# Attention exponentials and expert rows transposed by DMA instead of TensorE, with four score banks and new instruction orders

## The edit

The 128x128 blocks of exponentials are laid side by side in one tile of four buffers (`pp`), and one DMA transpose per unit (`turn_p`) puts them into `pt`; the TensorE transposes and VectorE copies go. The two PSUM banks that held them become score banks three and four. The expert rows are transposed by two DMA transposes per expert straight from the table in HBM; only their last columns are still loaded as they are. The image values are stored in blocks of three heads, with one row for each head and zeros elsewhere (written by a broadcast store at the start), so that a unit's 48 rows come by one load into each half of the partitions; their tile has one buffer instead of two. The first expert weights are loaded at the first step of the loop rather than near its end. The order of each engine's list in a step, and in the last steps, is new.

```diff
-    vimg_d = nc.dram_tensor("vimg_d", (NI * IT, 2, H * (DH + 1)), F16, kind="Internal").ap()
+    vimg_d = nc.dram_tensor("vimg_d", (NI * IT * 3, 2 * H * (DH + 1)), F16, kind="Internal").ap()
...
+                sp.wait_ge(c_zv, 1)
+                sp.dma_start(vimg_d.rearrange("(p a) n -> p a n", p=P), zv[:, :].unsqueeze(1).broadcast_to((P, NI * IT * 3 // P, 2 * H * (DH + 1)))).then_inc(zvd, 16)
...
-        vi = sb("vi", [P, 2, 2, 2, 4, 3, DH + 1], F16, att)
+        vi = sb("vi", [P, 2, 2, 4, 3, DH + 1], F16, att)
...
-        ph = sb("ph", [P, 2, 3, P], F16, att)
-        pl = sb("pl", [P, 2, 3, P], F16, att)
-        pi = sb("pi", [P, 2, 2, 4, IT], F16, att)
-        pt = sb("pt", [P, 2, 7, P], F16, att)
+        pp = sb("pp", [P, NPB, 7, P], F16, att)
+        ph, pl = pp[:, :, 0:3, :], pp[:, :, 3:6, :]
+        pi = pp[:, :, 6, :].rearrange("p n (t m) -> p n t m", t=2)[:, :, :, 0:3 * IT].rearrange("p n t (c r) -> p n t r c", r=3)
+        pt = sb("pt", [P, NPB, 7, P], F16, att)
...
+        sbank = sps + [b[:, :].bitcast(F32) for b in ptp]
...
-            def transpose_p(off, u):
-                p = s - off
-                if not live(p):
-                    return
-                bank = ptp[u % 2]
-                wait(pe, "pll", 8 * p + u + 1)
-                wait(pe, "ptv", 8 * p + u - 1)
-                for r in range(3):
-                    pe.transpose(bank[:, r * P:(r + 1) * P], ph[:, u % 2, r, :], ident[:, :])
-                    mm = pe.transpose(bank[:, (3 + r) * P:(4 + r) * P], pl[:, u % 2, r, :], ident[:, :])
...
-            def evac(off, u):
...
-                v.tensor_copy(pt[:, u % 2, 0:n, :], ptp[u % 2][:, 0:n * P].rearrange("p (n c) -> p n c", n=n)).then_inc(S["ptv"], 1)
...
+            def turn_p(off, u):
+                p = s - off
+                if not live(p):
+                    return
+                n = 7 if isb(p) else 6
+                wait(sp, "pll", 8 * p + u + 1)
+                if isb(p):
+                    wait(sp, "pli", 8 * (p - 2) + u + 1)
+                wait(sp, "pvd", 8 * p + u + 1 - NPB)
+                sp.dma_start(pt[:, u % NPB, 0:n, :], pp[:, u % NPB, 0:n, :].rearrange("p n c -> p (n c)"),
+                             transpose=True).then_inc(S[f"ptt{u % NPB}"], 16)
...
-            def load_vi(off):
-                p, q = s - off, (par + off) % 2
+            def load_vi(off, j):
+                p = s - off
...
-                for j in range(2):
-                    src = vimg_d[bass.ds((2 * (p - 2) + j) * IT, IT)].rearrange("k z (g r d) -> k z g r d", g=4, r=3)
-                    for r in range(3):
-                        for t in range(2):
-                            p0 = 64 * t + 16 * r
-                            sp.dma_start(vi[p0:p0 + 16, q, j, :, :, r, :].rearrange("k z g d -> k (z g) d"),
-                                         src[:, :, :, r, :].rearrange("k z g d -> k (z g) d")).then_inc(S["vil"], 16)
+                wait(sp, "pvd", 8 * (p - 1) + 4 * j + 4)
+                r0 = 3 * (2 * (p - 2) + j) * IT
+                for t in range(2):
+                    sp.dma_start(vi[64 * t:64 * t + 48, j, :, :, :, :].rearrange("k z g r d -> k (z g r d)"),
+                                 vimg_d[r0:r0 + 3 * IT]).then_inc(S[f"vil{j}"], 16)
...
+            if s < TAIL:
+                turn_p(2, 5)
+                load_h(-1)
+                turn_p(2, 6)
+                turn_p(2, 7)
+                load_vi(1, 0)
+                load_res(2)
+                store_h(3)
+                store_v(1)
+                turn_p(1, 0)
+                turn_p(1, 1)
+                turn_p(1, 2)
+                turn_a(2, 0)
+                turn_p(1, 3)
+                turn_a(2, 1)
+                load_vi(1, 1)
+                turn_p(1, 4)
...
+                for hf in range(2):
+                    wait(sp, f"xtd{hf}", 16 * n)
+                    r0 = n * CAP + hf * HALF
+                    sp.dma_start(xgt[:, place, :, hf * HALF:(hf + 1) * HALF], xg_d[r0:r0 + HALF, 0:D].bitcast(F16),
+                                 transpose=True).then_inc(S[f"xtd{hf}"], 16)
...
-                        mm = pe.transpose(o, xg[0:BLK[b], 1 - par, b, c * DH:(c + 1) * DH].bitcast(F16), ident[0:BLK[b], 0:BLK[b]])
...
-                    i = v.tensor_copy(xgt[:, 1 - par, :, b * P:b * P + BLK[b]],
-                                      xtb[q % 2][:, (b % 2) * 3 * P:((b % 2) * 3 + 3) * P].rearrange("p (c n) -> p c n", c=3)[:, :, 0:BLK[b]])
```

More of the change, by code:

```diff
@@ L63 @@
 NQ = 12
+NPB = 4
 def head_of(pos):
@@ L151, in build @@
         him = sb("him", [P, 4, D], F32, early)
+        zv = sb("zv", [P, 2 * H * (DH + 1)], F16, early)
         c_set = sem("c_set")
+        c_zv = sem("c_zv")
+        zvd = sem("zvd")
         ld_x = sem("ld_x")
@@ L663, in live, with turns @@
             return 0 <= p < NPAIR
+        def turns(p, u):
+            return 8 // NPB * p + u // NPB + 1
         def unit(u):
@@ L717, in scores @@
                         wait(pe, "kic", 2 * (p - 2) + 2)
-                wait(pe, "exd", 8 * p + 2 * d)
+                wait(pe, "exd", 8 * p + 2 * d - 2)
                 lo = 0 if isb(p) else IT
@@ L755, in pv @@
                 j, g = unit(u)
-                wait(pe, "ptv", 8 * p + u + 1)
+                wait(pe, f"ptt{u % NPB}", 16 * turns(p, u))
                 if u % 2 == 0:
@@ L760, in pv @@
                     wait(pe, "pjl", 10 * p + 7 + u // 2)
-                if u == 0:
-                    if isb(p):
-                        wait(pe, "vil", 16 * 12 * (p - 1))
+                if g == 0 and isb(p):
+                    wait(pe, f"vil{j}", 16 * 2 * (p - 1))
                 z = u % 2 * 195
@@ L844, in step_pe @@
             if s < TAIL:
-                scores(1, 0)
+                merge(3, 1)
+                transpose_x(0)
+                item(1, 9)
+                pv(2, 4)
+                pv(2, 5)
                 item(0, 0)
                 item(0, 1)
-                pv(2, 5)
-                transpose_p(2, 6)
-                transpose_p(2, 7)
+                scores(1, 2)
+                count(4)
                 item(0, 2)
-                scores(1, 1)
                 pv(2, 6)
-                transpose_r(3)
@@ L855, in step_pe @@
                 pv(2, 7)
                 item(0, 3)
+                scores(1, 3)
+                transpose_r(3)
                 item(0, 4)
+                pv(1, 0)
+                item(0, 5)
+                pv(1, 1)
+                scores(0, 0)
                 router(3)
[L859 to L862, removed]
                 item(0, 6)
-                pv(1, 0)
+                pv(1, 2)
                 merge(2, 0)
-                pv(1, 1)
@@ L903, in rowmax @@
                 lo = 0 if isb(p) else IT
-                v.tensor_reduce(nm[:, u % 2, :], sps[u % 2][:, 0:3 * SEQ].rearrange("p (r c) -> p r c", r=3)[:, :, lo:SEQ],
+                v.tensor_reduce(nm[:, u % 2, :], sbank[u % 4][:, 0:3 * SEQ].rearrange("p (r c) -> p r c", r=3)[:, :, lo:SEQ],
                                 X, ALU.max, negate=True).then_inc(S["mxd"], 1)
-            def evac(off, u):
[L908 to L913, removed]
-                v.tensor_copy(pt[:, u % 2, 0:n, :], ptp[u % 2][:, 0:n * P].rearrange("p (n c) -> p n c", n=n)).then_inc(S["ptv"], 1)
             def inv(off, b):
@@ L1264, in step_dve @@
             if s < TAIL:
-                low(1, 9)
-                norm_h(3)
+                start_at(4)
+                place_img(6, 4)
+                top_at(4)
+                inv(2, 1)
+                rowmax(1, 1)
+                chosen(4)
+                total(4)
+                one_hot(4)
+                norm(2, 1)
+                low(1, 7)
+                low(1, 8)
+                rowmax(1, 2)
+                residual(3)
+                stats2(3)
+                inv_total(4)
@@ new lines, in step_dve @@
+                rowmax(1, 3)
+                aggr2(3)
+                low(1, 9)
+                keep_k(1)
+                var_h(3)
+                stats(-1)
+                inv(2, 2)
+                shares(4)
+                marks(4)
+                norm(2, 2)
+                aggr(-1)
+                low(0, 0)
+                var_x(-1)
+                norm_h(3)
+                low(0, 1)
+                place_img(5, 2)
+                rowmax(1, 4)
+                counted(4)
+                inv(2, 3)
@@ L1267, in step_dve @@
                 both(4)
+                low(0, 2)
+                norm(2, 3)
+                rowmax(1, 5)
                 pick(4)
-                rowmax(1, 0)
-                rowmax(1, 1)
                 inv_both(4)
-                place_img(5, 0)
+                low(0, 3)
                 slot(4)
+                fill(4)
                 address(4)
[L1275 to L1279, removed]
@@ L1298, in step_dve @@
-                low(0, 3)
-                low(0, 4)
-                rowmax(1, 4)
-                rowmax(1, 5)
```

(179 more changed lines are left out.)

262 lines of the change are left out of this document (58 added, 204 removed).

## What the kernel has to compute

```python
h = tokenize(x)                     # 32 images -> 16 tokens of 192 each
h = concatenate([h, txt], axis=1)   # 32 sequences of 16 + 128 = 144 tokens
# attention, 12 heads of 64
n = layernorm(h)
QK = einsum('hbqk,hbsk->hbqs', Q(n), K(n))
soft = softmax((QK + causal) / 8, axis=-1)
h = h + W_O @ einsum('hbqs,hbsv->hbqv', soft, V(n))
# mixture of 8 experts, top 2, capacity 864 (192 -> 768 -> 192)
x = layernorm(h)
h = h + sum_e cw[e] * (gelu(x @ w1[e] + b1[e]) @ w2[e] + b2[e])
```

## Baseline

| quantity | value |
|---|---|
| time, median of 3 runs (lowest to highest) | 808.25 us (807.95 to 808.97) |
| the profiled execution: its time / its span | 806.84 us / 804.9 us |
| busy: TensorE, VectorE, ScalarE, GpSimd | 703.8, 625.0, 561.7, 508.7 us |
| DMA queue of SyncE: share of the 16 engines | 35.4% |
| VectorE copies of the transposed exponentials (L914) | 144, mean 604 ns, 85.8 us |
| TensorE transposes of the expert rows (L1794) | 144 + 24, busy 15.3 us, idle before them 17.1 us |
| DMA transposes of the attention output (L1746) | 36, median 4.1 us to landing |

### Its profile

The page is one execution under the profiler, slowest core; times in us unless marked ns, Lnnn a source line. Parts: engine busy times, 40 slices in busy tenths (PEclk is TensorE's granted clock), DMA queues, the critical chain, the costliest instruction groups (busy, mean ns, idle before and its releaser), DMA issues. The chain is left out here.

```text
span 804.9 us, 24497 instructions
## 1 busy us (share of the span) xinstructions
PE 703.8 (87%) x9107; PEld 583.3 (72%) x9107; DVE 625.0 (78%) x1812; ACT 561.7 (70%) x1347; POOL 508.7 (63%) x612
## 2 busy tenths in 40 slices
PE   3699489999999999999999999887309999999994
PEld 3599357888888888788888887765206777777774
DVE  6883268899999999999999999997355656666751
ACT  1877158888788888787887878864136766767760
POOL 7846525666677788778887787866630554445455
PEclk9899699999999999999999999998658999999998
DMA  8954113442333433434343445832117655665233
GB/s 282 237 143 91 49 61 110 81 77 55 57 85 78 95 72 73 90 76 97 61 92 76 91 108 101 156 64 56 43 37 217 128 107 124 151 147 97 29 35 35
DMA packets 153479, 77.71 MB, mean 97 GB/s; under 512 B 104494, under 2 KB 147995, under 8 KB 153104
## 3 DMA queue, kind: packets, MB, share of 16 engines
q1 hardware_dynamic: 142096, 65.40, 35.4%
q0 software_dynamic: 11264, 10.74, 8.2%
HBM read 39.60 MB, written 24.15 MB: 79 GB/s over the span
## 5 line engine op out<-in xcount | busy, mean ns | idle before, releaser
L1913 POOL DMA_INDIRECT out<-y,tok x56 | 90.8, 1621 | 112.3 <-DVE y L1881 94.0
L1571 POOL TENSOR_TENSOR pl<-p,ph 128x384 f16<-128x384 f32 x144 | 130.9, 916 | 47.0 <-ACT ph L1421 45.4
L1403 ACT ACTIVATE p<-sps,nm 128x144 f32<-128x144 f32 (+1 forms) x432 | 126.8, 388 | 22.7 <-DVE nm L904 16.1
L686 PE MATMUL pj<-xt,wqkvh 128*128 128x256 f16 x648 | 108.4, 277 | 8.6 <-DVE qk L942 7.0
L1892 DVE TENSOR_TENSOR h<-g,h 128x432 f16<-128x432 f32 x96 | 58.4, 609 | 69.3 <-ACT h L1843 69.0
L1620 POOL DMA_INDIRECT xg_d<-rows,sli x64 | 66.1, 1034 | 43.1 <-DVE sli L1225 32.7
L914 DVE COPY pt<-ptp 128x896 f16<-128x896 f16 (+1 forms) x144 | 85.8, 604 | 1.8 <-PE ptp L748 0.9
L904 DVE TENSOR_REDUCE nm<-sps 128x3 f32<-128x432 f32 (+1 forms) x144 | 81.8, 589 | 6.7 <-PE sps L732 6.6
L1386 ACT ACTIVATE qk<-pj 128x512 f16<-128x512 f32 x108 | 64.2, 618 | 29.1 <-PE pj L686 29.1
L686 PE MATMUL pj<-xt,wqkvl 128*128 128x256 f16 x432 | 83.7, 276 | 0.0
L942 DVE SCALAR_TENSOR_TENSOR qk<-pj,qk 128x512 f16<-128x512 f32 x108 | 72.1, 681 | 14.6 <-ACT qk L1386 14.2
(11 more groups left out here) (247 smaller groups left out, 2279.2 us busy)
## 6 DMA issues: line engine op xcount, KB each, us to landing
stage<-in_L_ffn_w SPq DMA_DIRECT2D x16, 384.0 KB, 6.2
xg_d<-zbuf SPq DMA_DIRECT2D x8, 588.0 KB, 6.0
xg<-xg_d SPq DMA_DIRECT2D x8, 588.0 KB, 4.2
stage<-in_L_ffn_w SPq DMA_DIRECT2D x8, 576.0 KB, 6.5
out<-h SPq DMA_DIRECT2D x36, 96.0 KB
vi<-vimg_d SPq DMA_DIRECT2D x192, 16.2 KB
hin<-in_txt SPq DMA_DIRECT2D x16, 192.0 KB, 2.8
hres<-in_txt SPq DMA_DIRECT2D x16, 192.0 KB, 2.9
```

What stands on the lines that cost most here:

```text
L686: mm = pe.matmul(bank[:, t * 256:(t + 1) * 256], (wqkvh, wqkvl)[w][:, b, c:c + P], xt[:, q, e, :], start=i == 0, stop=i == 4)
L1403: i = a.activation(p32[:, u % 2, r, lo:SEQ], sps[u % 2][:, r * SEQ + lo:(r + 1) * SEQ], ACT.Exp, bias=nm[:, u % 2, r:r + 1])
L1571: g.tensor_tensor(pl[:, u % 2, :, :], p32[:, u % 2, :, IT:SEQ], ph[:, u % 2, :, :], ALU.subtract).then_inc(S["pll"], 1)
L1913: g.indirect_dma_start(out, bass.IndirectOffsetOnAxis(ap=tok[0:n, 1 - par, u, :], axis=0), y2[0:n, 1 - par, u, :], None, compute_op=ALU.ad ...
```

## Expected

TensorE was taken to bound the attention, at about 21.5 us a pair after the change, counted as 22.3. The sum 808 - 38 (attention) - 9 (experts) gave about 761 us; with a little given back, 764 us, range 735 to 806.

## On the chip

The edit saved 2.2% of the run time.

The kernel after takes 790.27 us (median of 4 runs, 789.71 to 791.49), the kernel before 808.1 us beside it: a ratio of 0.9779, interval 0.9762 to 0.9796. It is 18 us faster, not 44.

A forecast was written before the change was run, and what follows sets the result against it.

The forecast's parts named there:

- 38 us in the attention: Attention: each pair of sequences takes 2.4 us less, for 16 pairs some 38 us.
- 9 in the experts: Experts: 168 row transposes of 56 ns leave TensorE, nearly always busy there, for another 9 us.
- less a little: Hand-ordered end: a little of the gain is given back by the 4 us landing of each turn.
- let this through, rather than adding to it: Four score banks, deeper order and fewer image loads only allow the gain and add none of their own.
- not 2.4: Attention: a pair shortens by 2.4 us, from about 24.7 to 22.3 us.
- TensorE sets the pace: Steady attention: TensorE, busy 98.14 us of 100, sets the pace; a pair takes about 24.7 us.
- 22.3: Attention after the change: a pair takes 22.3 us, as three close engines don't fill one another's gaps.
- TensorE at 21.5 us a pair: Attention after the change: TensorE sets a pair at about 21.5 us, ScalarE at 20.9, GpSimd at 19.6.
- copies of 4.8 us a pair: Attention: 144 evictions of 604 ns leave VectorE, 4.8 us a pair.
- The price on the DMA queue: Attention queue: 10 transposes a pair at 1.42 us, about 14 us; with loads some 19 us, under 22.
- the slower end of 910 us: Attention queue: turns of 2.71 us and loads take 32 us a pair, ending near 910 us; slower 0.14.

## Looking back

### Why the kernel became faster by less than half of the forecast

**The outcome.** Forecast was 764 us from 808, by 38 us in the attention and 9 in the experts, less a little; measured was 790.27. The kernel became 18 us faster because 47 us gained in the attention and the experts stand against 30 us lost at the start. The largest single loss is the way the image values are stored: 12 stores of 1,024 pieces of 130 bytes, ahead of the turns (the DMA transposes of the exponentials) in one queue. With the values stored as whole rows of 3,120 bytes (which leaves out the selection of a row's three heads) the kernel took 772.16 us instead of 790.27, so these pieces cost 18 us. With the zeros stored earlier and the expert weights loaded later as well it took 766.87. That this is close to the forecast is in part luck, as the parts below differ from it.

**The step that failed: the fewer image loads "let this through, rather than adding to it".** The new layout of the image values, with the deeper order and the score banks, was taken to make room for the gain and to have no price of its own. The sum had the terms of a pair in the middle and of an expert, and no term for the start. The image loads became fewer because the stores became more: 12 instead of 4, in pieces. The six stores of a pair took 18.0 us, and those of the next 18.9, from the first issue to the last landing; in the kernel before a store landed after 3.1 us (median). In the DMA records of the trace a piece of 130 bytes took 51 ns on average on its engine where it was written to HBM (half of them 18 ns or less, the slowest tenth over 120); a read of the same size took 16 ns on average in the kernel before. That happens only twice, before the third pair, and so the queue's time per pair could not show it; but there nothing else is ready, and TensorE waited 16.0 us for the first turns, ScalarE 16.6. The Trainium skill ("DMA: Bandwidth & Descriptors", Specifications) says that transfers under 512 B make the DMA engine read, modify and write; the trace agrees so far as the rate of these stores goes, 52 GB/s in pieces and 257 in whole rows, and no run shows the reading and modifying itself.

The rest of the start is the broadcast store of 4,680 KB of zeros, 14.7 us, behind which the store of the image tokens took 11.2 us to land (2.3 us in the kernel before), and the expert weights, which stood between the first two loads of rows. With both moved, and the pieces left as they were, the first projection started at 93.8 us (92.6 in the kernel before, 102.3 after), but only 3.9 us of this reached the end. With all three edits the fourth pair started 2.5 us later than in the kernel before, so the new orders can have had only a small part in the loss.

**The gain in the attention: forecast 38 us, measured 40.9.** That the two numbers are close is luck. From pair 4 to pair 18 the kernel gained 27.2 us: the mean distance from one pair to the next fell by 1.9 us, from 25.3 to 23.4, and the usual one by 1.6, not 2.4. The other 13.7 us came after the start of pair 18, where the forecast had a little given back. That TensorE sets the pace was only half of what held the pairs. With as many matmuls put back on TensorE as transposes had gone, the kernel took 822.78 us and the mean distance was 24.9 us; with 4.7 us a pair put back on VectorE it took 816.33 us, and the mean distance was 24.9 us too. Either load takes back 21 of the 27.2 us, so these needed both reliefs. The end is another matter: from the first projection of pair 18 to the last output projection the kernel before took 66.8 us, the kernel after 53.1, the one with TensorE's load 55.0 and the one with VectorE's 55.3. Either load takes back about 2 of the 13.7 us. The rest goes most likely to the new lists of the last steps, with the four banks and the depth, which were forecast to add nothing; these were not run apart, and the two loads were not put back together.

**What held a pair at 23.1 us, not 22.3.** The forecast had TensorE at 21.5 us a pair (from its busy share and 24.7 us it comes to 21.1), ScalarE and GpSimd close behind, and VectorE no longer among them, as it lost copies of 4.8 us a pair. From 250 to 450 us TensorE was busy 187.26 us of 200, 21.6 us of a pair, and of the 12.7 us left it waited 11.8 for VectorE:

```profile
PE pj L706 <- DVE v L923: 8.3, 7, 1.6
PE pj L718 <- DVE v L923: 2.2, 1, 2.2
PE pj L700 <- DVE qk L919: 1.3, 1, 1.3
```

So the relief of VectorE was over-sized. Its busy time in this stretch was 191.93 us before and 192.23 after, with some 8% more pairs in it (63 and 68 reductions of scores, 8 a pair): about 1.8 us less a pair, not 4.8. Three short operations of the router, from the groups of 250 to 450 us, of the kernel before and then after (count, busy us, mean ns):

```profile
L1071 DVE TENSOR_TENSOR dl<-mx 128x16 f32<-128x16 f32 x8 | 1.3, 165 | 0.0
L1225 DVE TENSOR_TENSOR sli<-sl,ov 128x4 int32<-128x4 f32 x8 | 1.3, 160 | 0.0
L1024 DVE TENSOR_SCALAR ve<-mv 128x2 f32<-128x2 f32 x7 | 1.2, 175 | 0.2
```

```profile
L1048 DVE TENSOR_TENSOR dl<-mx 128x16 f32<-128x16 f32 x8 | 11.7, 1463 | 0.0
L1001 DVE TENSOR_SCALAR ve<-mv 128x2 f32<-128x2 f32 x8 | 10.0, 1250 | 0.0
...
L1202 DVE TENSOR_TENSOR sli<-sl,ov 128x4 int32<-128x4 f32 x9 | 6.4, 707 | 0.0
```

The same operations on the same shapes take 4 to 9 times as long, so part of this busy time is waiting. On the timeline of the kernel after such an operation ends where one of GpSimd ends:

```profile
304.39 0.92 POOL L1537 TENSOR_TENSOR pp<-p,pp 128x384 f16<-128x384 f32 x1
304.61 0.71 DVE L1202 TENSOR_TENSOR sli<-sl,ov 128x4 int32<-128x4 f32 x1
```

GpSimd ended at 305.31, VectorE at 305.32. This is no single case: in these 200 us of the kernel after, 55 of VectorE's operations took over 150 ns longer than the shortest of their kind in the two traces, 39.9 us in all, and 54 of the 55 ended within 50 ns after an operation of GpSimd; in the kernel before it was 18 operations and 14.4 us. The Trainium skill ("SBUF — State Buffer", Who interferes with whom) says that a VectorE instruction with two SBUF inputs contends with a GpSimd instruction that reads SBUF, and that the ports they share are an exclusive lock; the two rows of the timeline, where VectorE reads `sl` and `ov`, agree with it. No run took this wait away, so that it is what keeps a pair from 22.3 us is argued, not shown.

**The price on the DMA queue.** The queue was forecast to bear its 10 transposes a pair, and in the middle of the attention it did: a turn holds it for 1.24 us (median), and the slower end of 910 us, which needed 2.71 us for each, did not come. Nor do the DMA engines set the pace: with 48 instead of 80 blocks turned for a pair the DMA share fell from 0.97 to 0.67, the pair stayed at 23.1 us and the kernel at 790.46.

**The experts: forecast 9 us, measured 3.6.** The distance from expert to expert fell from 23.5 to 23.1 us, though 21 transposes of 56 ns, 1.2 us, had gone from each. TensorE is no longer always busy there; the stretch from 660 to 750 us, before and then after:

```profile
660.00:750.00 90.00, 89.26 (x821) 68.11 (x820) 58.37 (x147) 64.40 (x112) 44.14 (x28) 1.00 0.60 125
```

```profile
660.00:750.00 90.00, 86.57 (x752) 64.69 (x750) 53.24 (x123) 66.07 (x114) 43.29 (x27) 1.00 0.60 118
```

So the freed time turned into waiting for the other engines (from 620 to 770 us the longest of TensorE's waits was for VectorE's `y`, 5.1 us in all, and 1.1 before); which of them sets the expert's pace was not tried. Another 2.4 us came between the last output projection and the first expert.

### What to carry to other kernels

When a change makes the many loads of a loop cheaper by laying data out another way, price the stores that make the layout, by their packets and not their bytes alone, and at the place where they run: here 12 one-time stores cost 18 us since the first work of the pipeline stood behind them in the same queue. When work is taken off the engine that sets the pace, ask which engine is next, here VectorE within a microsecond or two of a pair, and count on no more than the distance between them; busy time that leaves an engine can come back there as waiting. A busy share near 1, of the DMA engines or of VectorE, is tested by changing that load alone: the one was no bound, and the other held waiting.

### What the runs showed of the hardware

- DMA transposes between SBUF tiles ran beside nearly full compute engines at no cost that shows: with 80 blocks of 128x128 f16 a pair or with 48, a pair took 23.1 us. The packets of 256 bytes took about 26 ns each on average by the trace's records.
- The DMA share of the profile passes 1 (1.46 from 130 to 140 us): the times of packets in flight on one engine overlap, so 0.97 does not by itself mean that no more would go in.
- Writes to HBM in pieces of 130 bytes took 51 ns each on average, reads of such pieces 16 ns.
- Short operations of VectorE took up to 1,463 ns on average instead of 165, and ended within 50 ns after an operation of GpSimd: their busy time held waiting.
